# A DLRM tower on one core: inner units first, gather ids first in the queue, and the first layer's weight loaded in whole after the fourth field group's copies

## The chip, the core and the metric

The kernel runs on one core of a Trainium2 chip. Times are device microseconds (us) of one execution from its start to its end. A profiled execution gives in addition a trace: its span runs from the first to the last instruction, and times inside it are counted from the span's start. The engines are called PE (TensorE; PEld are its weight loads), DVE (VectorE), ACT (ScalarE), POOL (GpSimd) and SP (SyncE, which here only issues transfers). SPq, ACTq and POOLq are their instruction streams where they issue transfers.

## What is computed

For each of 512 samples 40 embedding rows of 32 numbers are picked by ids, each pair of fields i < j gives one number through a 32x32 matrix of its own, and the 780 numbers with 16 dense ones go through three layers:

```python
e = jnp.stack([tbl_0[ids[:, 0]], ..., tbl_39[ids[:, 39]]], axis=1)
iidx, jidx = jnp.triu_indices(40, k=1)
z = jnp.einsum('bpd,pde,bpe->bp', e[:, iidx, :], bilinear_matrices, e[:, jidx, :])
h = jnp.concatenate([z, dense_ctx], axis=1)
h = jnp.maximum(h @ W_top1 + b_top1, 0.0)
h = jnp.maximum(h @ W_top2 + b_top2, 0.0)
y = h @ W_top3
```

W_top1 is 796x512, W_top2 512x256, W_top3 256x1; all is float32.

## The kernel before

**Tiling.** Fields go in ten groups of four (`FIELD`), so that a group is a tile of 128 partitions (4 fields x 32 numbers) by 512 samples, `xt[:, t, :]`. Two neighbouring groups (0 and 1, 2 and 3, ...) are a couple. Four groups, 0, 1, 3 and 5 (`HOT_POS`), have small tables and are picked on the chip: DVE compares the ids with row numbers (`hot`, L428, and twice ACT instead, `BY_SCALAR`), and PE multiplies table pieces with these ones and zeros in 36 rounds of 12 matmuls (`pick`, L513; 8, 8, 10 and 10 rounds for the four groups). ACT makes the table pieces (`plane`, L354) and puts each finished group together out of PSUM (`rebuild`, L373 and L374), which `x_out` counts, two per group. The other six groups (2, 4, 6, 7, 8, 9) are gathered: POOL issues 96 indirect transfers (L281) once `ids_sb` has come, and DVE transposes each group's rows into `xt` (`turned`, L434), at the places in its program that `AFTER["turn"]` names.

**Units.** A unit (t, u) is one group against another: PE multiplies group u by the unit's matrices (4 matmuls in the program, L499) into one and a third of three PSUM slots, DVE multiplies the result with group t in two halves (L452, `prod_done` counts halves), and two units later PE sums it over partitions (L571, "sum"). A unit with t = u is an inner unit: it holds the pairs inside a group and those of the couple that are left, and DVE's partner is a mixture of the rows of both groups. That mixture is made by six transfers inside SBUF for each group g (`MIX`, L332, 64 to 192 KB each), issued by SP; DVE waits for all six (`mixed[g]`). SP issues them for g = 0, 1, 2, ... in turn and before each waits until groups g and g^1 are there (`x_there`: `x_out` for a picked group, `turned` for a gathered one). Group 2 is gathered and is the first to be transposed, group 3 is picked.

**Order.** `UNIT` lists the 50 units. For each couple come the units against earlier groups and then its two inner units. A line after the loop changes the first four, so that (2, 0), (2, 1), (0, 0), (1, 1) stand first and (3, 0), (3, 1), (2, 2), (3, 3) follow. Units 0 and 1 are multiplied while the last rounds of picking still run (`EARLY_UNIT`: before round 33 and after round 35).

**First layer.** The first layer runs beside the units, block by block of the sums (`L1_STEP`), half a step (4 matmuls, L469) after each unit from unit 6 on (`AFTER["l1"]`). The first of them waits for `w1_in`, a part of the first layer's weight (blocks 0 to 4, `W1_EARLY`, 1280 KB), which lies in the room of the tables of the picked groups. SP issues its load as soon as 16 rounds are done (L320, `picked(1)`), the rest of it (512 KB) and the second layer's weight (512 KB) after all 36 rounds, at `g == HEAD_AFTER` of the loop over g. ACT waits for the second layer's weight and the biases (`head_in`) before it takes the first layer's first result (L393).

All work on an engine runs in program order, and so does what one engine issues to its transfer queue; PE's order of matmuls is the list that `schedule()` makes: at each k unit k, sum k - 2, then the half step of the first layer.

Of the kernel before, what the change touches and what calls it, by code (L numbers as in the profile page):

```python
# [52 lines left out]
UNIT = []  # L53
for c in range(COUPLES):
    UNIT += [(t, u) for t in (2 * c, 2 * c + 1) for u in range(2 * c)] + [(2 * c, 2 * c), (2 * c + 1, 2 * c + 1)]

UNIT[0:4] = UNIT[2:4] + UNIT[0:2]

INNER_PLACE = [0, 1, 3, 2]
MIX_RING = 2  # L60

MIX = [(0, 0, DIM, False), (0, DIM, P, True), (1, 0, 2 * DIM, False), (1, 2 * DIM, P, True),
       (2, 0, 3 * DIM, False), (2, 3 * DIM, P, True)]
HEAD_AFTER = 2
W1_EARLY = 5


# [33 lines left out]

AFTER = {
    "l1": list(range(6, UNITS)),
    "turn": [0, 8, 18, 24, 32, 38],
}


# [27 lines left out]
def picked(o):  # L135

    return sum(HOT_ROWS[:o + 1])
# [7 lines left out]
def bass_dlrm_tower(nc, ids, rows, hot_ids, numbers, negatives, hot_tables, dense, mats, w1, b1, w2, b2, w3, select, out):  # L145
    steps = schedule()

    def x_there(engine, t):

        if t in HOT_POS:  # L150
            engine.wait_ge(x_out, 2 * HOT_POS.index(t) + 2)
        else:
            engine.wait_ge(turned, GATHER_POS.index(t) + 1)
# [4 lines left out]
    def mix_slot(g, s):  # L158

        return GROUPS + 3 * (g % (2 * MIX_RING)) + s if s < G - 1 else g ^ 1  # L160

    with ExitStack() as ctx:
        def sb(name, shape, dt=F32):
            return ctx.enter_context(nc.sbuf_tensor(name, shape, dt))
# [4 lines left out]
        def sem(name):  # L169
            return ctx.enter_context(nc.semaphore(name))  # L170

        ids_sb = sb("ids_sb", [P, 2, GATHERS * CHUNKS], I32)
# [26 lines left out]
        w1_sb = weight_cols[:, 0:BLOCKS * N1].rearrange("p (b n) -> p b n", b=BLOCKS)  # L199
# [33 lines left out]
        ids_in = sem("ids_in")  # L233
# [9 lines left out]
        w1_in = sem("w1_in")  # L243
# [6 lines left out]
        hot_used = sem("hot_used")  # L250
# [22 lines left out]
        @block.gpsimd  # L273
        def _(pool):
            pool.wait_ge(ids_in, 16)
            nc.gpsimd.tensor_tensor(row[:], ids_sb[:, 0, :], ids_sb[:, 1, :], ALU.add).then_inc(row_done, 1)
            pool.wait_ge(row_done, 1)
            for g in range(GATHERS):
                for c in range(CHUNKS):
                    n = g * CHUNKS + c  # L280
                    pool.indirect_dma_start(out=x_rows[:, g, c, :], out_offset=None, in_=rows,  # L281
                                            in_offset=bass.IndirectOffsetOnAxis(ap=row[:, n:n + 1], axis=0)
                                            ).then_inc(gathered[g], 16)
            for n, (b, m) in enumerate(L1_STEP):
                if b > 0:
                    pool.wait_ge(t_out, n + 1)
                    if b > 1:
                        pool.wait_ge(joined, L1_STEP.index((b - 1, m)) - M1 + 1)
                    nc.gpsimd.tensor_tensor(h1[:, m, :], part_sb[b][:, m * BATCH:(m + 1) * BATCH], h1[:, m, :],  # L289
                                            ALU.add).then_inc(joined, 1)  # L290

        @block.sync
        def _(sp):
            def load_mats(c):
                sp.dma_start(m_sb[:, MAT0[c]:MAT0[c + 1], :], mats[:, MAT0[c]:MAT0[c + 1], :]).then_inc(mats_in[c], 16)

            def load_hot_ids(o):
                sp.dma_start(hot_id[:, o, :], hot_ids[:, o, :]).then_inc(hot_id_in[o], 16)  # L298

            def load_tables(o):  # L300
                cols = slice(0, HOT_ROWS[o] * DIM)
                sp.dma_start(table[:, o, :, cols], hot_tables[:, o, :, cols]).then_inc(table_in[o], 16)

            load_hot_ids(0)
            sp.dma_start(ids_sb[:], ids).then_inc(ids_in, 16)  # L305
            load_tables(0)
            load_hot_ids(1)
            load_tables(1)
            load_hot_ids(2)
            load_tables(2)  # L310
            load_hot_ids(3)
            load_tables(3)
            for c in range(len(MAT_CHUNKS)):
                load_mats(c)
            sp.dma_start(b1_sb[:], b1).then_inc(head_in, 16)
            sp.dma_start(b2_sb[:], b2).then_inc(head_in, 16)
            sp.dma_start(w3_sb[:], w3).then_inc(head_in, 16)

            sp.wait_ge(hot_used, picked(1))
            sp.dma_start(w1_sb[:, 0:W1_EARLY, :], w1[:, 0:W1_EARLY, :]).then_inc(w1_in, 16)  # L320
            for g in range(GROUPS):
                if g == HEAD_AFTER:
                    sp.wait_ge(hot_used, len(ROUND))
                    sp.dma_start(w1_sb[:, W1_EARLY:, :], w1[:, W1_EARLY:, :]).then_inc(w1_rest_in, 16)
                    sp.dma_start(w2_sb[:], w2).then_inc(head_in, 16)
                if g >= 2 * MIX_RING:

                    sp.wait_ge(prod_done, 2 * UNIT.index((g - 2 * MIX_RING, g - 2 * MIX_RING)) + 2)
                x_there(sp, g)
                x_there(sp, g ^ 1)  # L330
                for part, p0, p1, own in MIX:
                    sp.dma_start(xt[p0:p1, mix_slot(g, part), :],  # L332
                                 xt[p0:p1, g if own else g ^ 1, :]).then_inc(mixed[g], 16)
            sp.wait_ge(y_out, 1)
            sp.dma_start(out.rearrange("(q b) o -> q (b o)", q=QUARTERS), y[0:P:DIM, :]).then_inc(stored, 16)
            sp.wait_ge(stored, 16)
# [126 lines left out]
        def _(pe):  # L463
# [16 lines left out]
            def first_steps(k):  # L480

                nonlocal chunks_seen
                t, u = UNIT[k]
                if MAT0[chunks_seen] <= k:
                    pe.wait_ge(mats_in[chunks_seen], 16)
                    chunks_seen += 1
                if all(w != u for _, w in UNIT[:k]):
                    x_there(pe, u)
                for s in range(G):
                    half = 2 * k + s // 2  # L490
                    slot = half % Y_SLOTS
                    place = INNER_PLACE[s] if t == u else s
                    if s % 2 == 0 and half >= Y_SLOTS:

                        pe.wait_ge(prod_done, half - Y_SLOTS + 1)
                    elif s % 2 == 0:
                        pe.wait_ge(x_out, 2 * half + 2)
                    rows = slice(s * DIM, (s + 1) * DIM)
                    last = nc.tensor.matmul(y_ps[:, 2 * slot + place % 2, :], m_sb[rows, k, :], xt[rows, u, :],  # L499
                                            start=True, stop=True)  # L500
                    if s % 2 == 1:
                        last.then_inc(y_done, 1)
# [176 lines left out]
```

## Time and profile before

| | us |
|---|---|
| median of 3 runs | 302.12 (301.92 to 303.04) |
| the profiled execution | 301.73 |
| its span | 299.9 |

The span falls in two parts. Up to about 158 us groups are picked: PE does its rounds quickly until 11 us, then almost at a standstill until 142 us, then quickly again. From there to 284 us the units run, and then the last block and the two last layers. To read the rows: the page gives each engine's busy time in 40 slices of 7.5 us, and below them the clock granted to TensorE in tenths. A row of the timeline is a run of like instructions: start, length from first start to last end, engine, line, operation, output<-inputs, how many, and in brackets how long the engine stood idle before it and what ended that.

### The profile page before, as it was taken

The page shows a single profiled execution, that of the slowest core. Times are in us where ns is not written, and L with a number is a line of the kernel's source. Part 1 is how long each engine was busy: PE and PEld are TensorE (multiplying, and loading weights), DVE is VectorE, ACT ScalarE, POOL GpSimd, SP SyncE. Part 2 cuts the span into 40 slices and gives each one's busy share as a digit, 9 for nine tenths or more (in the row PEclk, how much of TensorE's full clock was granted, in tenths as well). Part 3 has the DMA queues.
Part 4 walks back from the last instruction along what each step waited for, and adds up shares of the span by engine and source line. Part 5 has one row for each costly group of instructions (what it writes and reads, how often), then busy time and mean ns, then how long its engine had stood idle before and what let it go on. Part 6 is the DMA issues. An engine that isn't in the chain of part 4 may idle for free.

```text
span 299.9 us, 4043 instructions
## 1 busy us (share of the span) xinstructions
PE 202.6 (68%) x1726; PEld 61.1 (20%) x1726; DVE 148.9 (50%) x146; ACT 43.8 (15%) x58; POOL 116.6 (39%) x119
## 2 busy tenths in 40 slices
PE   6845432212212212215999999999999999999996
PEld 2211000000000000001543332233232323222231
DVE  3531100010000000011888999999999999999730
ACT  1910220000000000000742002011102020111132
POOL 2777777777777777700000000031322213131300
PEclk9995555555555555555899999999999999999999
DMA  7992001010000000000675715000051000600000
GB/s 216 410 410 60 11 13 15 13 13 13 13 13 13 13 13 13 13 3 0 196 193 168 189 55 157 2 0 2 2 171 43 0 2 10 185 19 3 2 0 0
DMA packets 12586, 20.02 MB, mean 67 GB/s; under 512 B 3716, under 2 KB 6664, under 8 KB 12440
## 3 DMA queue, kind: packets, MB, share of 16 engines
q1 hardware_dynamic: 9032, 18.10, 19.0%
q0 software_dynamic: 3072, 1.58, 3.4%
q8 instruction: 13, 0.21, 0.3%
q10 hardware_dynamic: 464, 0.09, 0.2%
q14 instruction: 5, 0.04, 0.0%
HBM read 11.89 MB, written 0.00 MB: 40 GB/s over the span
## 4 chain that ended last, share of the span: by engine, by line
PE 64%; issue 31%; DMA 2%; DVE 2%; ACT 1%; SPq 0%; DVEq 0%
PE y_ps L499 19%; PE y_ps L513 17%; PE z_ps L571 16%; PE t_ps L469 6%; PE y_ps L469 4%; DMA table<-hot_tables 2%; DVE prod L452 2%; PE t_ps L513 1%; PE z_ps L513 1%; ACT plane L354 0%; ACT hot_id L411 0%; PE t_ps L592 0%; SPq L305 0%; SPq L298 0%; ACT y L414 0%
## 5 line engine op out<-in xcount | busy, mean ns | idle before, releaser
L452 DVE TENSOR_TENSOR prod<-y_ps,xt 128x1024 f32<-128x1024 f32 x100 | 117.0, 1218 | 8.2 <-PE y_ps L499 4.1
L281 POOL DMA_INDIRECT x_rows<-rows,row x96 | 92.6, 964 | 29.2 <-issue 28.9
L428 DVE TENSOR_SCALAR hot<-hot_id,number 128x2048 bf16<-128x2048 int16 x34 | 24.4, 767 | 128.6 <-remote 116.1
L513 PE MATMUL y_ps<-hot,plane 128*32 128x512 bf16 x200 | 39.0, 446 | 63.1 <-issue 62.0
L499 PE MATMUL y_ps<-xt,m_sb 32*128 32x512 f32 x400 | 61.0, 640 | 0.0
L571 PE MATMUL z_ps<-prod,sel 128*32 128x512 f32 x400 | 53.2, 604 | 0.2 <-DVE prod L452 0.2
L289 POOL TENSOR_TENSOR hot_id<-hot,hot_id 128x512 f32<-128x512 f32 x8 | 10.2, 1278 | 95.0 <-ACT hot L397 95.0
L513 PE MATMUL y_ps<-hot,table 128*32 128x512 bf16 x100 | 22.0, 446 | 20.8 <-issue 19.4
L513 PEld LDWEIGHTS y_ps<-hot,plane 128*32 128x32 bf16 x200 | 10.3, 102 | 87.6 <-issue 84.5
L469 PE MATMUL t_ps<-z_t,table 128*32 128x256 f32 x352 | 27.1, 379 | 0.0
L499 PEld LDWEIGHTS y_ps<-xt,m_sb 32*128 32x128 f32 x400 | 18.6, 182 | 23.4 <-issue 12.0
L373 ACT ACTIVATE xt<-y_ps 128x512 bf16<-128x512 f32 x3 | 2.2, 748 | 124.8 <-PE y_ps L513 104.9
L469 PEld LDWEIGHTS t_ps<-z_t,table 128*32 128x32 f32 x352 | 11.4, 110 | 26.3 <-issue 26.3
L289 POOL TENSOR_TENSOR hot_id<-x_rows,hot_id 128x512 f32<-128x512 f32 x6 | 7.7, 1279 | 22.7 <-ACT x_rows L397 22.7
L571 PEld LDWEIGHTS z_ps<-prod,sel 128*32 128x32 f32 x400 | 8.0, 107 | 37.8 <-DVE prod L452 20.1
L513 PEld LDWEIGHTS y_ps<-hot,table 128*32 128x32 bf16 x100 | 5.5, 103 | 31.9 <-issue 29.5
L289 POOL TENSOR_TENSOR hot_id<-plane,hot_id 128x512 f32<-128x512 f32 x4 | 5.1, 1280 | 15.5 <-ACT plane L397 15.5
L354 ACT ACTIVATE plane<-table 128x512 bf16<-128x512 uint8 (+2 forms) x10 | 9.0, 960 | 4.5 <-DMA table<-hot_tables 4.5
L397 ACT ACTIVATE hot<-t_ps 128x512 f32<-128x512 f32 x8 | 4.8, 596 | 26.8 <-PE t_ps L469 26.8
L513 PE MATMUL y_ps<-z_t,table 128*32 128x512 bf16 x4 | 2.3, 586 | 8.9 <-issue 8.9
L469 PE MATMUL y_ps<-hot_id,w_sb 128*32 128x512 f32 x64 | 7.0, 592 | 0.0
L400 ACT ACTIVATE z_t<-z_ps 128x512 f32<-128x512 f32 x6 | 3.6, 597 | 23.7 <-PE z_ps L571 23.7
(39 smaller groups left out, 70.6 us busy)
## 6 DMA issues: line engine op xcount, KB each, us to landing
xt<-xt SPq DMA_DIRECT2D x20, 192.0 KB, 2.6
xt<-xt SPq DMA_DIRECT2D x20, 128.0 KB, 2.5
hot_id<-hot_ids SPq DMA_DIRECT2D x4, 512.0 KB, 4.2
x_rows<-rows,row POOLq DMA_INDIRECT x96
table<-hot_tables SPq DMA_DIRECT2D x2, 640.0 KB
table<-w SPq DMA_DIRECT2D x1, 1280.0 KB, 6.7
xt<-xt SPq DMA_DIRECT2D x20, 64.0 KB, 2.7
table<-hot_tables SPq DMA_DIRECT2D x2, 512.0 KB, 5.6
```

Of the source, the lines that this page charges most:

```text
L281: pool.indirect_dma_start(out=x_rows[:, g, c, :], out_offset=None, in_=rows, in_offset=bass.IndirectOffsetOnAxis(ap=row[:, n:n + 1], axis= ...
L289: nc.gpsimd.tensor_tensor(h1[:, m, :], part_sb[b][:, m * BATCH:(m + 1) * BATCH], h1[:, m, :], ALU.add).then_inc(joined, 1)
L354: nc.scalar.activation(plane[:, o % PIECE_RING, byte, :, cols], low_byte(table[:, o, :, :], byte)[:, :, cols], ACT.Copy, scale=256.0 if by ...
L373: nc.scalar.activation(halves(words, BF16)[:, :, 1], hot_bank(o, 0), ACT.Copy).then_inc(x_out, 1)
L397: nc.scalar.activation(part_sb[b][:, m * BATCH:(m + 1) * BATCH], t_ps[:], ACT.Copy).then_inc(t_out, 1)
L400: nc.scalar.activation(z_t[:, k, :], z_ps[:], ACT.Copy).then_inc(z_out, 1)
L428: nc.vector.tensor_scalar(ones(k).rearrange("p f b -> p (f b)"), hot_id[:, o, :], number[:, o, r:r + 1], None, ALU.is_equal).then_inc(hot_ ...
L452: nc.vector.tensor_tensor(prod[:, k % PROD_UNITS, 2 * half:2 * half + 2, :], y_ps[:, 2 * slot:2 * slot + 2, :], partners[half], ALU.mult). ...
L469: last = nc.tensor.matmul(bank[q * DIM:(q + 1) * DIM, :], weights[:, q * DIM:(q + 1) * DIM], columns, start=start, stop=stop, skip_group_c ...
L499: last = nc.tensor.matmul(y_ps[:, 2 * slot + place % 2, :], m_sb[rows, k, :], xt[rows, u, :], start=True, stop=True)
L513: done = nc.tensor.matmul(bank[f * DIM:(f + 1) * DIM, :], piece[:, f, r * DIM:(r + 1) * DIM], ones(j)[:, f, :], start=first, stop=last, sk ...
L571: last = nc.tensor.matmul(z_ps[s * DIM:(s + 1) * DIM, :], window, prod[:, k % PROD_UNITS, place, :], start=first, stop=(k == last_unit(b)) ...
```

## The change

Four things change. The line that put units (2, 0) and (2, 1) ahead of (0, 0) and (1, 1) goes, and with it the transposition of group 2 moves from ahead of unit 0 to ahead of unit 2 on DVE. The ids of the gathers are issued ahead of the first picked group's ids on SP. The load of the first layer's blocks 0 to 4 leaves its place behind round 16 and stands with the rest of that weight. And that place is at g = 4 of SP's loop, no longer at g = 2.

```diff
-UNIT[0:4] = UNIT[2:4] + UNIT[0:2]
-
 INNER_PLACE = [0, 1, 3, 2]
...
-HEAD_AFTER = 2
+HEAD_AFTER = 4
 W1_EARLY = 5
...
-    "turn": [0, 8, 18, 24, 32, 38],
+    "turn": [2, 8, 18, 24, 32, 38],
...
+            sp.dma_start(ids_sb[:], ids).then_inc(ids_in, 16)
             load_hot_ids(0)
-            sp.dma_start(ids_sb[:], ids).then_inc(ids_in, 16)
             load_tables(0)
...
-            sp.wait_ge(hot_used, picked(1))
-            sp.dma_start(w1_sb[:, 0:W1_EARLY, :], w1[:, 0:W1_EARLY, :]).then_inc(w1_in, 16)
             for g in range(GROUPS):
                 if g == HEAD_AFTER:
                     sp.wait_ge(hot_used, len(ROUND))
+                    sp.dma_start(w1_sb[:, 0:W1_EARLY, :], w1[:, 0:W1_EARLY, :]).then_inc(w1_in, 16)
                     sp.dma_start(w1_sb[:, W1_EARLY:, :], w1[:, W1_EARLY:, :]).then_inc(w1_rest_in, 16)
                     sp.dma_start(w2_sb[:], w2).then_inc(head_in, 16)
```

What stands in a row on SP from the end of its first loads on, before (the transfers xt<-xt are the copies for the mixtures, five rows a group; table<-w of 2560 columns is blocks 0 to 4 of the first layer's weight, of 1024 its rest, and w_sb<-w the second layer's):

```order
L317 DMA w_sb<-w 128x64
L320 DMA table<-w 128x2560 [waits hot_used]
L332 DMA xt<-xt 32x512 [waits x_out]
...
L332 DMA xt<-xt 32x512
L324 DMA table<-w 128x1024 [waits hot_used]
L325 DMA w_sb<-w 128x1024
L332 DMA xt<-xt 32x512 [waits x_out,turned]
L332 DMA xt<-xt 96x512
```

The same place in the changed kernel, with the two ends of the copies of groups 0 to 3:

```order
L315 DMA w_sb<-w 128x64
L329 DMA xt<-xt 32x512 [waits x_out]
...
L329 DMA xt<-xt 32x512 [waits x_out,turned]
...
L329 DMA xt<-xt 32x512 [waits turned,x_out]
...
L329 DMA xt<-xt 32x512
L320 DMA table<-w 128x2560 [waits hot_used]
L321 DMA table<-w 128x1024
L322 DMA w_sb<-w 128x1024
```

The 1280 KB stood ahead of the copies of group 0 and stand now behind those of group 3, of which the ones of group 2 wait for `turned`, the transposition of group 2.

What stands in a row on DVE from the last comparisons to unit 4, before:

```order
L428 TENSOR_SCALAR hot<-hot_id,number 128x2048 [waits hot_used] x8
L434 STREAM_TRANSPOSE xt<-x_rows 128x512 [waits gathered0]
L452 TENSOR_TENSOR prod<-y_ps,xt 128x1024 [waits y_done,turned]
L452 TENSOR_TENSOR prod<-y_ps,xt 128x1024 [waits y_done] x3
L452 TENSOR_TENSOR prod<-y_ps,xt 128x1024 [waits y_done,x_out,mixed0]
L452 TENSOR_TENSOR prod<-y_ps,xt 128x1024 [waits y_done]
L452 TENSOR_TENSOR prod<-y_ps,xt 128x1024 [waits y_done,x_out,mixed1]
L452 TENSOR_TENSOR prod<-y_ps,xt 128x1024 [waits y_done]
```

The same place in the changed kernel:

```order
L425 TENSOR_SCALAR hot<-hot_id,number 128x2048 [waits hot_used] x8
L449 TENSOR_TENSOR prod<-y_ps,xt 128x1024 [waits y_done,x_out,mixed0]
L449 TENSOR_TENSOR prod<-y_ps,xt 128x1024 [waits y_done]
L449 TENSOR_TENSOR prod<-y_ps,xt 128x1024 [waits y_done,x_out,mixed1]
L449 TENSOR_TENSOR prod<-y_ps,xt 128x1024 [waits y_done]
L431 STREAM_TRANSPOSE xt<-x_rows 128x512 [waits gathered0]
L449 TENSOR_TENSOR prod<-y_ps,xt 128x1024 [waits y_done,turned]
L449 TENSOR_TENSOR prod<-y_ps,xt 128x1024 [waits y_done] x3
```

The transposition moved behind four halves of products. PE's list of matmuls has the same rows in the same places in both kernels; the first layer's first half step stands behind unit 6 and sum 4 and waits for `w1_in` in both.

## Rows read from the trace of the kernel before

**Rows 1.** The page: PE and its granted clock by slices of 7.5 us.

```profile
PE   6845432212212212215999999999999999999996
...
PEclk9995555555555555555899999999999999999999
```

**Rows 2.** Timeline, the end of the slow stretch of the rounds on PE.

```profile
126.98 0.94 POOL L281 DMA_INDIRECT x_rows<-rows,row  x1 [0.30 <-issue]
...
129.05 0.59 PE L513 MATMUL y_ps<-hot,plane 128*32 128x512 bf16 x1 [2.21 <-issue]
...
141.68 1.45 PE L513 MATMUL y_ps<-z_t,plane 128*32 128x512 bf16 x8
```

**Rows 3.** Timeline of PE around the first layer's first half step (L469).

```profile
170.46 1.07 PE L571 MATMUL z_ps<-prod,sel 128*32 128x512 f32 x8
170.91 0.13 PEld L469 LDWEIGHTS t_ps<-z_t,table 128*32 128x32 f32 x4 [0.30 <-issue]
...
171.88 1.14 PE L499 MATMUL y_ps<-xt,m_sb 32*128 32x512 f32 x8
...
180.01 1.14 PE L499 MATMUL y_ps<-xt,m_sb 32*128 32x512 f32 x8
...
182.50 1.14 PE L499 MATMUL y_ps<-xt,m_sb 32*128 32x512 f32 x8
```

**Rows 4.** Timeline of SP's transfers, 144 to 182 us.

```profile
144.44 0.33 SPq L320 DMA_DIRECT2D table<-w  x1
...
145.88 8.21 SPq L332 DMA_DIRECT2D xt<-xt  x12
...
160.80 8.18 SPq L332 DMA_DIRECT2D xt<-xt  x12
...
176.27 6.17 SPq L332 DMA_DIRECT2D xt<-xt  x9
```

**Rows 5.** Timeline of DVE from the last comparisons to unit 8.

```profile
154.27 0.70 DVE L434 STREAM_TRANSPOSE xt<-x_rows 128x512 f32<-128x512 f32 x1
155.84 2.36 DVE L452 TENSOR_TENSOR prod<-y_ps,xt 128x1024 f32<-128x1024 f32 x2 [0.87 <-PE y_ps L499]
158.90 13.98 DVE L452 TENSOR_TENSOR prod<-y_ps,xt 128x1024 f32<-128x1024 f32 x12 [0.70 <-PE y_ps L499]
...
175.51 0.70 DVE L434 STREAM_TRANSPOSE xt<-x_rows 128x512 f32<-128x512 f32 x1
```

**Rows 6.** Transfers by size: how many, KB each, median us from issue to landing.

```profile
table<-w SPq DMA_DIRECT2D x1, 1280.0 KB, 6.7
xt<-xt SPq DMA_DIRECT2D x20, 64.0 KB, 2.7
table<-w SPq DMA_DIRECT2D x1, 512.0 KB, 3.9
...
ids_sb<-ids SPq DMA_DIRECT2D x1, 96.0 KB, 4.1
...
number<-numbers ACTq DMA_DIRECT2D x1, 20.0 KB, 4.3
```

**Rows 7.** Stretches: bounds, length, busy time by engine, granted clock (PEclk), DMA share, GB/s.

```profile
145.00:146.00 1.00, 1.00 (x20) 0.58 (x16) 0.55 (x2) 1.00 (x3) 0.00 (x0) 0.80 0.92 143
...
297.00:298.00 1.00, 0.42 (x8) 0.16 (x8) 0.00 (x0) 0.30 (x2) 0.00 (x0) 1.00 0.00 0
298.00:299.00 1.00, 0.00 (x0) 0.00 (x0) 0.00 (x0) 0.00 (x0) 0.00 (x0) 1.00 0.00 0
299.00:300.00 1.00, 0.00 (x0) 0.00 (x0) 0.00 (x0) 0.00 (x0) 0.00 (x0) 0.50 0.01 2
```

**Rows 8.** Timeline of the start: the ids' issue, what waits for them, the first pieces.

```profile
1.19 0.42 SPq L305 DMA_DIRECT2D ids_sb<-ids  x1
...
5.31 0.78 POOL L276 TENSOR_TENSOR row<-ids_sb 128x96 int32<-128x96 int32 x1 [4.87 <-DMA ids_sb<-ids]
...
7.31 2.19 ACT L354 ACTIVATE plane<-table 128x512 bf16<-128x512 uint8 x4 [3.88 <-DMA table<-hot_tables]
```

## The prediction, made before the changed kernel ran

> **What bounds the kernel now.** I read the slices of the page first. PE is busy nine tenths of nearly every slice from 142.5 us on, and two or three tenths of most slices between 22 and 135 us, at half clock [rows 1]. So the time is two stretches in a row: the rounds of picking, which end at about 158 us, and then the units and layers, in which PE is the engine that always has work. The timeline of the first stretch shows PE nearly at a standstill: single matmuls, 2.8 us from one to the next, with nothing in the profile that they wait for ("issue"), while POOL issues gathers 1.25 us apart. The last gather is issued at 126.98 us, PE goes on at its slow pace and is free only at 141.68 us [rows 2]. Third comes the timeline around unit 6, where the first layer begins: PE takes its first weights for it at 170.91 us with only 0.30 us of idle time before, and from unit 10 (180.01) to unit 11 (182.50) a unit, a sum and half a step of the layer take 2.49 us [rows 3]. PE sets the pace there, so whatever holds PE at that place holds the end. DVE is the bound for a short while before: 12 halves of products without a gap from 158.90 us, 13.98 / 12 = 1.165 us each [rows 5].
>
> **The first layer's weight.** This is the part that decides. Before, its 1280 KB were issued at 144.44 us [rows 4] and took 6.7 us to land [rows 6]: in place at 151.1, 20 us before PE wanted them. In the changed kernel they stand behind the copies of groups 0 to 3. When are they issued? The copies of groups 0 and 1 begin at 145.88 as before, since they wait for ACT's rebuild of group 1, which the change doesn't move, and 12 of them take 8.21 us of SP's time [rows 4]. Those of group 2 wait for its transposition on DVE, and that now stands behind the four halves of units 0 and 1. DVE starts the two halves of unit 0 at 155.84 and those of unit 1 at 158.90, both times released by PE [rows 5], whose rows don't move; so the fourth half ends at 158.90 + 2 x 1.165 = 161.23, and the transposition (0.70 us) at 161.93. SP reacts in 0.06 us (175.51 + 0.70 = 176.21 for the next transposition, first copy after it 176.27) [rows 4, 5]. Twelve copies take 8.2 us more: 170.2. There the weight is issued, and with 6.7 us it lands at 176.9. PE wants it at 170.91, and 0.7 us later with the transposition in DVE's full stretch: 171.6. So PE stands for some 5.3 us, and what follows is 176.9 - 170.91 = **6.0 us** late. The delay of 0.7 us lies inside these 6.0 and isn't counted again. Nothing catches it up: PE is in order, each unit, sum and half step behind the wait queues behind it, DVE runs out of products within two units, and ACT and POOL only see results later.
>
> The Trainium skill ("DMA: Bandwidth & Descriptors", section "Anatomy of one DMA — SWDGE (gpsimd) path") fits one DMA of the other path as 2.0 us + bytes / 436e3; for 1280 KB that is, as an estimate from the page, 5.0 us, and by it PE would be held 1.7 us less and the forecast be 307.7. The row's 6.7 us is on this very queue and for this very transfer, so the sum goes by the row.
>
> **What the stall gives back.** From unit 7 (171.88) to unit 11 (182.50) PE takes 10.62 us for four units [rows 3], against 4 x 2.49 = 9.96 at its own pace: DVE, with another transposition at 175.51 [rows 5], still holds it up. After a stall DVE has nothing outstanding, and this falls away: **-0.6 us**.
>
> **The clock.** At the end of the trace PE's last work lies in the stretch 297 to 298, the clock is full until 299 and half from there [rows 7]. So it falls after one to two us with nothing to do, and a stall of 5.3 us will nearly surely show it. Its way back is seen once: PE is free again at 141.68 at half clock [rows 1, 2], and the stretch 145 to 146 has a mean of 0.80, so full clock from 145.4 [rows 7]: 3.7 us at 1.2 instead of 2.4 GHz, of which half is lost. The units' matmuls are limited by columns as the rounds' are: **+1.9 us**, between 0 (it doesn't fall) and 1.9.
>
> **The ids first.** They are issued at 1.19 now, 0.45 us behind the first picked ids, land after 4.1 us, and POOL begins at 5.31 [rows 6, 8]. Issued at the very start they would land after 2.7 us if they behaved as a 64 KB copy in a quiet queue, 1.9 us sooner than now, or after 4.3 us as the `number` transfer, which goes out at that moment in the same crowd, 0.3 us sooner [rows 6]. I take the latter. What is a sooner start of the gathers worth? Probably nothing: if the slow stretch of PE belongs to the gathers, it begins and ends sooner by the same time, and the rounds that PE loses ahead of it at full pace it makes good behind it at full pace. **0 us**, between -1.9 (only the end moves) and +0.5 (only the beginning moves). The first picked ids come half a us later, but PE starts with the table, which ACT also waits for until 7.31 [rows 8], and its place behind the same bytes is unchanged.
>
> **Inner units first.** Same instructions, same durations. DVE now needs the mixtures of group 0 at 155.84 and of group 1 at 158.90. Their last copies are issued by 150.0 and 154.1 and a copy lands in about 2.7 us [rows 4, 6]; they no longer queue behind 1280 KB. Hidden, with 3 and 2 us to spare: **0**. If that cover went, each us of lateness would cost a us. The mixture of group 3 lands by 173, and its unit 7 is behind the stall.
>
> **Second layer's weight.** It lands last of three, 1024 KB behind the first: from the two rows of `table<-w`, 768 KB more take 2.8 us, so 3.7 us more, at 180.6. ACT needs it, with the biases, before it hands over the first result. PE's half steps 0 and 1 with unit 7 and sum 5 between take until about 179.8 at full clock, later at half, and PE wants the result back two us after. **0**, up to +0.8 if the queue is slower.
>
> **Sum.** 299.9 + 6.0 - 0.6 + 1.9 = 307.2 us of span. The profiled execution took 301.73 for a span of 299.9, and the median is 302.12, so 2.2 us go on top: **309.4 us**, 2.4% slower.
>
> **Rivals.**
> (a) The stall comes, the clock stays up. For it: after 299 is the only clean fall in the trace. Against: 5.3 us is well over what was enough there. 307.5 us.
> (b) PE is held twice, by the weight and then by the second layer's weight in ACT's wait, or the landing is slower with group 3's copies still in the engines: 1.5 to 3 us more, 311 to 312.4. The three loads together are 2304 KB in one piece, which no row shows.
> (c) The stall doesn't come: SP's copies and the weight together would have to take 9.6 us instead of 14.9 after the transposition. No row is near that. Then 0.7 us of transposition less the 0.3 us of earlier ids: 302.5, no change.
> (d) Faster. PE gets free 14.7 us after the last gather's issue [rows 2]. If that lag is a backlog that builds up at the start, when gathers meet the flood of loads, an earlier start ahead of the flood could take much of it away, and all later work with it. From 9 us of the lag on, this beats the stall; with all but 2 us of it gone the time is 309.4 - 12.7 = 296.7. Against it: the start moves by 0.3 to 1.9 us only, and PE's pace is steady for 100 us after the flood.
>
> **Chances.** Forecast 0.66, (a) 0.14, (b) 0.08, (c) 0.05, (d) 0.07. The range takes in (a), with the ids' -1.9 and some of the page's shorter landing below, and most of (b) above: 304.8 to 311.9. Half a per cent, about what a measurement of this kernel can tell from no change, is 1.5 us: faster 0.07, within 0.05, slower 0.88.
>
> **What would show it.** In the trace after: SP's big load issued near 170, PE's first L466 weights (the same step, by its new line number) idle for about 5 us "<- DMA", the granted clock at half for some 4 us from about 175 or 177, then unit after unit at 2.5 us, and 8.2 us for each dozen of copies. The products of units 0 and 1 should be released by PE, not by a transfer. The forecast is wrong if PE is free of its slow stretch at another time than 141.7, give or take one us, if the transposition ends well ahead of 161.9, or if the load lands faster than in 6 us.

## The result: the changed kernel is 2.0% slower

| | before | changed |
|---|---|---|
| median, us (10 executions each) | 302.02 | 308.25 |
| all executions | 300.48 to 303.04 | 305.9 to 309.32 |
| span of the profiled execution | 299.9 | 306.1 |

The ratio is 1.0196, with a 95% interval of 1.0165 to 1.0227. The forecast was 309.4 in a range of 304.8 to 311.9, 2.4% slower. In later comparisons, on other chips, executions of one and the same kernel lay up to 7 us apart, and intervals leave out what lies over 1.5% above a kernel's fastest. In the two short executions that were traced the difference lies ahead of unit 0, in how many matmuls PE got through in the slow stretch. So, where a run is about the second stretch, I also read its trace from unit 0's first matmul to the end of the span. In the kernel before that matmul is this one, and 299.9 - 154.60 = 145.3 us are left:

```profile
154.60 1.14 PE L499 MATMUL y_ps<-xt,m_sb 32*128 32x512 f32 x8
```

**Where the time went.** First the timeline of the changed kernel around the load and the first half step of the first layer. SP's transfers:

```profile
146.01 23.65 SPq L329 DMA_DIRECT2D xt<-xt  x24
169.70 0.58 SPq L320 DMA_DIRECT2D table<-w  x1
```

DVE, from unit 0 on:

```profile
155.43 2.35 DVE L449 TENSOR_TENSOR prod<-y_ps,xt 128x1024 f32<-128x1024 f32 x2 [1.50 <-PE y_ps L496]
...
158.56 2.35 DVE L449 TENSOR_TENSOR prod<-y_ps,xt 128x1024 f32<-128x1024 f32 x2 [0.77 <-PE y_ps L496]
...
160.83 0.70 DVE L431 STREAM_TRANSPOSE xt<-x_rows 128x512 f32<-128x512 f32 x1
...
179.44 2.36 DVE L449 TENSOR_TENSOR prod<-y_ps,xt 128x1024 f32<-128x1024 f32 x2 [6.28 <-PE y_ps L496]
```

And PE:

```profile
154.16 1.14 PE L496 MATMUL y_ps<-xt,m_sb 32*128 32x512 f32 x8
...
170.73 1.06 PE L568 MATMUL z_ps<-prod,sel 128*32 128x512 f32 x8
...
176.13 0.20 PEld L466 LDWEIGHTS t_ps<-z_t,table 128*32 128x32 f32 x8 [5.25 <-DMA table<-w]
176.13 1.08 PE L466 MATMUL t_ps<-z_t,table 128*32 128x256 f32 x8 [4.34 <-DMA table<-w]
177.14 0.52 PEld L496 LDWEIGHTS y_ps<-xt,m_sb 32*128 32x128 f32 x8 [0.81 <-issue]
```

The products of units 0 and 1 are released by PE and by no copy; the transposition follows them; SP issues 24 copies in one stretch with the wait for the transposition in its middle; the load goes out at 169.70 and PE stands until it has landed, 6.4 us later: 5.25 us from one weight load of PE to the next. DVE runs dry for 6.28 us. Against [rows 3] the first weights for the layer come at 176.13 and not at 170.91: 5.2 us of the 6.2 us between the spans.

The other 1.0 us is what the clock costs, less what PE gains elsewhere. Stretches of the changed kernel (bounds, length, busy time of PE, PEld, DVE, ACT, POOL, granted clock, DMA share, GB/s):

```profile
172.00:173.00 1.00, 0.00 (x0) 0.00 (x0) 1.00 (x2) 0.00 (x0) 0.00 (x0) 1.00 0.86 348
173.00:174.00 1.00, 0.00 (x0) 0.00 (x0) 0.16 (x1) 0.00 (x0) 0.00 (x0) 0.81 1.05 430
174.00:175.00 1.00, 0.00 (x0) 0.00 (x0) 0.00 (x0) 0.00 (x0) 0.00 (x0) 0.50 0.86 344
...
179.00:180.00 1.00, 1.00 (x8) 0.20 (x8) 0.56 (x1) 0.00 (x0) 0.00 (x0) 0.50 0.00 0
180.00:181.00 1.00, 1.00 (x16) 0.32 (x8) 1.00 (x2) 0.00 (x0) 0.00 (x0) 0.77 0.00 0
181.00:182.00 1.00, 1.00 (x16) 0.31 (x8) 1.00 (x2) 0.65 (x1) 0.00 (x0) 1.00 0.00 0
```

A mean of 0.81 puts the fall at 173.6, 1.8 us after PE's last matmul, and 0.77 puts the return at 180.5. PE works from 176.1 to 180.5 at 1.2 instead of 2.4 GHz: 4.3 us, of which half, 2.2 us, would be lost if PE had work without a gap. From the first half step to the end of the span the changed kernel takes 306.1 - 176.13 = 130.0 us, the one before 299.9 - 170.91 = 129.0.

**The first stretch.** The ids landed after 2.0 us instead of 4.1, and the first gather went out 2.9 us sooner than in the kernel before. PE's slow stretch ended 3.2 us sooner as well (138.51, was 141.68 [rows 2]); but unit 0 begins at 154.16, only 0.44 us sooner than its 154.60. From unit 0 to the end the changed kernel takes 151.9 us, 6.6 more than before.

### The profile page after: what moved, and what is told of

Same layout as the page of the kernel before. It is cut to its first block, busy times and chain, and to the rows that moved or that the text cites. A ratio compares the mean times of both kernels' runs of the same rounds, so it can differ in the third digit from the quotient of the medians.

```text
span 306.1 us, 4043 instructions
## 1 busy us (share of the span) xinstructions
PE 204.3 (67%) x1726; PEld 60.5 (20%) x1726; DVE 149.0 (49%) x146; ACT 43.8 (14%) x58; POOL 115.7 (38%) x119
## 4 chain that ended last, share of the span: by engine, by line
PE 59%; issue 31%; DMA 3%; DVE 3%; SPq 3%; ACT 0%; DVEq 0%
PE y_ps L496 16%; PE y_ps L510 16%; PE z_ps L568 14%; PE t_ps L466 6%; PE y_ps L466 4%; SPq L329 2%; DVE prod L449 2%; DMA table<-w 2%; DMA hot_id<-hot_ids 1%; PE t_ps L510 1%; PE z_ps L510 1%; DVE hot L425 1%; DVE xt L431 0%; ACT hot_id L408 0%; PE t_ps L589 0%
## 5 line engine op out<-in xcount | busy, mean ns | idle before, releaser
L449 DVE TENSOR_TENSOR prod<-y_ps,xt 128x1024 f32<-128x1024 f32 x100 | 117.1, 1218 | 14.7 <-PE y_ps L496 10.6
L510 PE MATMUL y_ps<-hot,plane 128*32 128x512 bf16 x200 | 36.2, 457 | 63.1 <-issue 62.7
L496 PE MATMUL y_ps<-xt,m_sb 32*128 32x512 f32 x400 | 62.2, 649 | 0.0
L568 PE MATMUL z_ps<-prod,sel 128*32 128x512 f32 x400 | 53.9, 611 | 0.2 <-DVE prod L449 0.2
L510 PE MATMUL y_ps<-hot,table 128*32 128x512 bf16 x100 | 20.9, 445 | 29.9 <-issue 29.4
L510 PEld LDWEIGHTS y_ps<-hot,plane 128*32 128x32 bf16 x200 | 9.0, 103 | 86.5 <-issue 84.1
L510 PEld LDWEIGHTS y_ps<-hot,table 128*32 128x32 bf16 x100 | 4.5, 101 | 43.0 <-issue 40.2
L394 ACT ACTIVATE x_rows<-t_ps 128x512 f32<-128x512 f32 x6 | 3.6, 596 | 22.4 <-PE t_ps L466 22.4
```

The source lines that it names most:

```text
L394: nc.scalar.activation(part_sb[b][:, m * BATCH:(m + 1) * BATCH], t_ps[:], ACT.Copy).then_inc(t_out, 1)
L449: nc.vector.tensor_tensor(prod[:, k % PROD_UNITS, 2 * half:2 * half + 2, :], y_ps[:, 2 * slot:2 * slot + 2, :], partners[half], ALU.mult). ...
L510: done = nc.tensor.matmul(bank[f * DIM:(f + 1) * DIM, :], piece[:, f, r * DIM:(r + 1) * DIM], ones(j)[:, f, :], start=first, stop=last, sk ...
L568: last = nc.tensor.matmul(z_ps[s * DIM:(s + 1) * DIM, :], window, prod[:, k % PROD_UNITS, place, :], start=first, stop=(k == last_unit(b)) ...
```

## Experiments

The kernels with the load early, the load late, the transposition early and the ids first ran on one chip with the kernel before (median 300.57). PE busy in the wait and the gathers after 16 and after all rounds ran on another (302.21), the gathers after 26 and after 31 rounds and half the gathers on a third (300.08), the two repeats on a fourth (299.97). The expectations are in us beside the 302.1 of the kernel before, so what they say against it is what to compare.

**The load back in its early place.**

```diff
+            sp.wait_ge(hot_used, picked(1))
+            sp.dma_start(w1_sb[:, 0:W1_EARLY, :], w1[:, 0:W1_EARLY, :]).then_inc(w1_in, 16)
             for g in range(GROUPS):
                 if g == HEAD_AFTER:
                     sp.wait_ge(hot_used, len(ROUND))
-                    sp.dma_start(w1_sb[:, 0:W1_EARLY, :], w1[:, 0:W1_EARLY, :]).then_inc(w1_in, 16)
...
-HEAD_AFTER = 4
+HEAD_AFTER = 2
```

> The changed kernel with the first layer's big load (1280 KB) back in its early place behind round 16, and the other weights back at g = 2; inner units and ids stay first. Theory (the lateness is PE's wait for this load): the wait is gone, what is left is 0.7 us for the transposition in DVE's full stretch less the 0.4 us that the first stretch ended sooner: 302.4 us, between 301.8 and 303.0. Rival (the order of the units costs: products wait for the copies of groups 0 and 1, which queue behind 1280 KB again, or the moved transposition costs more than itself): 304 to 308 us.

Median 301.08 us (295.36 to 302.25), 0.5 us over the kernel before. The interval, 0.9867 [0.9828, 0.9906], rests on the four shortest of its twelve executions and says nothing about the load. The profiled execution (span 293.9) is one of the four, so I read it from unit 0:

```profile
147.87 1.14 PE L497 MATMUL y_ps<-xt,m_sb 32*128 32x512 f32 x8
...
165.33 0.61 PE L467 MATMUL t_ps<-z_t,table 128*32 128x256 f32 x8
```

From there to the end it takes 293.9 - 147.87 = 146.0 us, against 145.3 before and 151.9 in the changed kernel. PE doesn't wait for the load, and what is left of the change is 0.7 us, the transposition's own length in DVE's full stretch, as expected. So the large part isn't there without the late load. The rival, that the order of the units costs, is out.

**The load late, and nothing else.**

```diff
-            sp.wait_ge(hot_used, picked(1))
-            sp.dma_start(w1_sb[:, 0:W1_EARLY, :], w1[:, 0:W1_EARLY, :]).then_inc(w1_in, 16)
...
-HEAD_AFTER = 2
+HEAD_AFTER = 4
...
                     sp.wait_ge(hot_used, len(ROUND))
+                    sp.dma_start(w1_sb[:, 0:W1_EARLY, :], w1[:, 0:W1_EARLY, :]).then_inc(w1_in, 16)
```

> The kernel before with nothing but the weight loads moved behind the copies of group 3. Theory (it takes the late transposition too, since the copies of group 2 wait for it): the transposition is done at 155, copies run from 145.9 to 154.1 and from 155.0 to 163.2, the load is issued at 163.2 and lands at 169.8, ahead of PE's 170.9: 302.0 us, between 301.5 and 303. Rival (the move behind the copies alone makes the wait): 306 to 308 us.

Median 299.61 us (297.17 to 303.5), ratio 0.9966 [0.9934, 0.9998]. SP's load, and PE's unit 0 and first half step:

```profile
154.34 1.14 PE L498 MATMUL y_ps<-xt,m_sb 32*128 32x512 f32 x8
...
162.34 1.44 SPq L322 DMA_DIRECT2D table<-w  x1
...
171.53 0.64 PE L468 MATMUL t_ps<-z_t,table 128*32 128x256 f32 x8 [0.26 <-DMA z_t<-dense]
```

The load is issued at 162.34, 0.9 us sooner than I said, lands 7.1 us later at 169.4, and PE doesn't wait for it. It waits for something that I hadn't on the list: the four small `dense` transfers that ACT issues from 165.0 on. That they are late because the three weights are in the DMA engines at the same time fits, but no run separates it. The wait is 0.3 us. From unit 0 (154.34) to the end of the span (300.1) it takes 145.8 us, 0.5 more than before and 6.1 less than the changed kernel. The median, 1.0 us below the kernel before, lies under the expectation, which was no change; the rival's 4 us and more are out.

**The transposition early, all else as changed.**

```diff
-    "turn": [2, 8, 18, 24, 32, 38],
+    "turn": [0, 8, 18, 24, 32, 38],
```

> The changed kernel with the transposition of group 2 back ahead of unit 0 and all else as changed. Theory: SP is not held before the copies of group 2, the load is issued 7 us sooner, near 163, and lands near 169.5, before PE wants it: no wait, no fall of the clock: 301.6 us, between 300.9 and 302.3. Rival (the load behind the copies is late in any case): 304 to 308 us.

Median 300.34 us (295.17 to 302.36), 0.2 us below the kernel before: one number of the table takes the 6 us away.

```profile
154.55 1.14 PE L496 MATMUL y_ps<-xt,m_sb 32*128 32x512 f32 x8
...
162.90 1.66 SPq L320 DMA_DIRECT2D table<-w  x1
...
171.94 0.64 PE L466 MATMUL t_ps<-z_t,table 128*32 128x256 f32 x8 [0.50 <-DMA z_t<-dense]
```

The load goes out 6.8 us sooner than in the changed kernel and lands after 7.5 us, at 170.4, 0.9 us later than I said; what PE waits for is `dense` again. From unit 0 to the end (span 300.6) it takes 146.1 us, against 151.9 in the changed kernel. So neither part makes the wait alone: the load behind the copies costs no wait for it while the transposition stands first, and the late transposition costs 0.7 us while the load stands first (previous run but one). Together they are a chain: DVE's products, the transposition, SP's copies, the load, PE.

**The ids first, and nothing else.**

```diff
-            load_hot_ids(0)
             sp.dma_start(ids_sb[:], ids).then_inc(ids_in, 16)
+            load_hot_ids(0)
```

> The kernel before with nothing but the gathers' ids issued first. Theory (PE's slow stretch begins and ends sooner by the same 3 us, and the rounds lost ahead of it are made good behind it): 301.6 us, between 301.0 and 302.2. Rival (PE's earlier freedom is kept): 299 us. Second rival (the first comparisons start later and that costs): 302.5 us.

Median 299.19 us of six, in two groups: 294.21 and 294.84, and 298.52 to 300.95; the interval of the three shortest is 0.9857 [0.9781, 0.9933]. That fits neither my theory nor a rival, so it ran again beside the changed kernel:

> The kernel before with the ids first, once more, beside the changed kernel on one chip. Theory (ids first open a second course of the first stretch in some executions): two groups of times again, near 294.5 and 300, so that the run as a whole is 0.99 to 1.00 times before. Rival (the short times belonged to that one chip): all between 299 and 302.5.

Median 300.3 us of twelve (297.31 to 301.1), ratio 1.0037 [0.9995, 1.0079], and here the kernel before had executions down to 296.16. The two groups didn't come again: eleven of the twelve lie between 299 and 301.1, nearly as the rival said. So the short times aren't a property of the ids' place; taken together ids first shows no gain that can be told from none. What sets the short execution of ids first apart can be seen in its trace. Matmuls that PE passed from the first gather on (count behind the first busy time), in the first 20 us and in the rest up to its freedom, in the kernel before:

```profile
6.38:26.38 20.00, 12.46 (x124) 3.87 (x123) 7.72 (x11) 8.09 (x8) 15.72 (x15) 0.90 0.90 342
26.38:141.68 115.30, 30.03 (x59) 5.35 (x58) 3.85 (x5) 3.59 (x4) 76.87 (x81) 0.50 0.08 12
```

in the changed one:

```profile
3.49:23.49 20.00, 12.66 (x92) 4.03 (x90) 6.78 (x9) 8.09 (x8) 15.43 (x16) 0.83 1.03 390
23.49:138.51 115.02, 29.33 (x52) 5.00 (x53) 3.24 (x4) 0.00 (x0) 76.73 (x81) 0.50 0.08 12
```

and in the short execution of ids first:

```profile
3.63:23.63 20.00, 15.42 (x142) 5.20 (x141) 9.25 (x13) 8.09 (x8) 15.88 (x14) 1.00 1.02 387
23.63:138.83 115.20, 37.76 (x136) 7.37 (x132) 7.76 (x10) 11.08 (x10) 80.39 (x82) 0.53 0.17 37
```

The stretch has the same length in all three, 135 us. But PE passes 183, 144 and 278 matmuls in it; of the rounds' own, without those on zeros that PE does at the very start, it's 181, 134 and 268. The changed kernel's stretch ends 3.2 us sooner and PE has some 45 matmuls more to make good (four rounds, 2.6 us at full pace), which is why so little of the 3.2 us arrives at unit 0. That difference is regular: in the first 20 us PE passes 80 to 92 matmuls in the five traces of ordinary executions that issue the ids first (the changed kernel, its repeat, the transposition early, PE busy, the ids first again), and 122 to 124 in the three that issue them second (the kernel before, the load late, half the gathers). PE's first round starts between 6.9 and 7.5 us in all of them, so an earlier first gather leaves PE less time at full pace. The short executions are another matter: 142 here, 147 in the run with the load early. Why these pass so many stays open.

**The changed kernel once more, beside it.**

> The changed kernel once more, on the chip of the next run. Theory: the wait of 5 us is there in every execution, 1.020 times before. Where an execution has the shorter first stretch that some with ids first had (about 294.5 against 300 us there), it comes out near 302 instead of 308, since the wait hangs on the copies, which move along with the end of the rounds. Rival (the shorter first stretch needs the old order of the units or the early weight): no execution below 305.

Median 306.85 us (303.21 to 307.81), ratio 1.022 [1.0135, 1.0305]; its trace has the same wait, 4.79 us:

```profile
152.68 1.14 PE L496 MATMUL y_ps<-xt,m_sb 32*128 32x512 f32 x8
...
175.11 1.08 PE L466 MATMUL t_ps<-z_t,table 128*32 128x256 f32 x8 [4.79 <-DMA table<-w]
```

Its fastest, 303.21, stands over the fastest of before (296.16) as the medians do, so short executions seem to come in the changed kernel too, though none was traced; the rival, no execution below 305, falls with two below it. The trace also shows how far the reading from unit 0 can be trusted: 305.8 - 152.68 = 153.1 us here and 151.9 in the first trace. The clock fell at 174.1, 3.8 us after PE's last matmul, came back at 181.0, and unit 7 with its sum and half step took 4.7 us and not 4.1. The kernel before and the two traces with nothing but the ids first agree in 145.3.

**PE busy in the wait.**

```diff
                         if n == 0:
-                            pe.wait_ge(w1_in, 16)
                             pe.wait_ge(x_out, 2 * HOTS)
+                            filler = hot[:, 0, 0, :]
+                            for _ in range(20):
+                                nc.tensor.matmul(t_ps[:], filler[:, 0:P], filler[:, 0:BATCH], start=True, stop=True)
+                            pe.wait_ge(w1_in, 16)
```

> The changed kernel with 20 matmuls of 512 columns on data of no use (the ring of ones and zeros) on PE ahead of its wait for the load, into the PSUM bank that is free there, so that PE is busy in most of the 5 us. Theory (the clock's fall costs 2.2 us of the lateness, the wait the rest): the wait ends at the same time, the clock stays full, 306.1 us, between 305.4 and 306.8. Rival (PE is ahead of DVE after a wait in any case, so that the half clock is hidden): 308 us as the changed kernel.

Median 307.15 us (306.07 to 308.81), 1.0177 times before [1.0142, 1.0211]; against the changed kernel's 1.0196 the intervals overlap. The trace tells more:

```profile
153.75 1.14 PE L496 MATMUL y_ps<-xt,m_sb 32*128 32x512 f32 x8
...
171.54 4.26 PE L544 MATMUL t_ps<-hot 128*128 128x512 bf16 x19 [0.16 <-issue]
176.20 0.64 PE L466 MATMUL t_ps<-z_t,table 128*32 128x256 f32 x8 [0.39 <-DMA table<-w]
```

The clock is full in every stretch from 170 to 181, the wait ends at 176.20, and from there to the end (span 304.8) it takes 128.6 us, 1.4 us less than the changed kernel and not 2.2 (its repeat took 130.7). Unit by unit it can be told where that comes from. Units 8 and 11 in the kernel before (unit 11 is in [rows 3]), in the changed one and here:

```profile
174.38 1.26 PE L499 MATMUL y_ps<-xt,m_sb 32*128 32x512 f32 x8
```

```profile
181.20 1.14 PE L496 MATMUL y_ps<-xt,m_sb 32*128 32x512 f32 x8
...
188.71 1.14 PE L496 MATMUL y_ps<-xt,m_sb 32*128 32x512 f32 x8
```

```profile
179.27 1.26 PE L496 MATMUL y_ps<-xt,m_sb 32*128 32x512 f32 x8
...
187.39 1.14 PE L496 MATMUL y_ps<-xt,m_sb 32*128 32x512 f32 x8
```

| us | before | changed | PE busy in the wait |
|---|---|---|---|
| first half step's weights to unit 8 | 3.47 | 5.07 | 3.07 |
| unit 8 to unit 11 | 8.12 | 7.51 | 8.12 |
| unit 11 to the end | 117.4 | 117.4 | 117.4 |

At half clock PE loses 2.0 us up to unit 8 and then gets 0.6 back, since DVE caught up meanwhile. At full clock it gets nothing back: DVE had run dry here too (5.37 us), and units 8 to 11 take 8.12 us as before. The 0.4 us in the first row come with any wait: before, the first weights were loaded while PE was still at the sum ahead. So my theory had the gross loss nearly right and its effect too large, and the rival, that it is all hidden, had the smaller part right.

**What is the slow stretch?** Three kernels start the gathers later.

```diff
             pool.wait_ge(row_done, 1)
+            pool.wait_ge(hot_used, picked(1))
```

> The kernel before with POOL waiting for round 16 before its first gather, some 11 us later than now. Theory (PE's slow stretch belongs to the gathers and holds a fixed number of PE's instructions, so that moving it moves no work): it begins and ends 11 us later, PE has 16 rounds done before, time 302 us, between 300 and 304. Rival (only its end moves): 313 us.

Median 304.95 us (301.64 to 305.76), 1.0091 [1.0059, 1.0123]: 2.7 us more for gathers 13 us later, just over the 2 us that my range allowed. (The trace is of the shortest execution, 301.64.) "Only the end moves" is out, but the move isn't quite free either. The first gather and PE's first rounds at its own pace again:

```profile
19.38 1.24 POOL L282 DMA_INDIRECT x_rows<-rows,row  x1 [13.38 <-PE y_ps L514]
```

```profile
151.19 2.01 PE L514 MATMUL z_ps<-hot,table 128*32 128x512 bf16 x3 [1.51 <-issue]
153.99 2.44 PE L514 MATMUL t_ps<-hot,plane 128*32 128x512 bf16 x8 [0.79 <-issue]
```

153.99 - 19.38 = 134.6 us, as before to within one of PE's slow steps of 1.4 us. The same wait for all rounds (`len(ROUND)`) in the changed kernel:

> The changed kernel with POOL waiting for all 36 rounds before its first gather. Theory as in the run with 16 rounds: the rounds end near 33 us at full pace, then 130 us of slow stretch, in which PE still passes some 250 instructions; these are now units and sums (32 instructions each, 2.07 us at full pace) and no rounds (24 instructions, 0.65 us), so 8 units are done in it and 15 us of the total fall away; the load and its wait lie inside it: 287 us, between 283 and 292. Rival (the stretch costs the same whatever PE does in it, or grows with fp32 matmuls): 300 to 308 us. Second rival (only the end moves): 325 us.

Median 300.05 us (298.94 to 300.35), ratio 0.9926 [0.9900, 0.9952]: faster than both kernels, but by 2 and 8 us and not by 15 and 21. That is in the range of the rival that the stretch costs the same whatever PE does in it. The stretch is where I put it, the first gather at 34.95 and PE back at a steady pace near 169. But PE passes only 94 matmuls in it:

```profile
34.95:54.95 20.00, 2.71 (x18) 0.46 (x12) 0.60 (x1) 0.48 (x1) 15.29 (x16) 0.66 0.09 13
54.95:169.00 114.05, 28.39 (x76) 6.26 (x76) 11.46 (x10) 0.60 (x1) 75.65 (x80) 0.50 0.18 47
```

The step that failed is "a fixed number of instructions". In the first 20 us, in which PE passes most, it had nothing to do, because it stood for group 2's gathers (20.60 us, "<- DVE prod"). And later it isn't PE alone that is held:

```profile
69.08 2.08 PE L497 MATMUL y_ps<-xt,m_sb 32*128 32x512 f32 x4
...
88.65 1.23 DVE L450 TENSOR_TENSOR prod<-y_ps,xt 128x1024 f32<-128x1024 f32 x1 [9.25 <-remote]
90.02 2.07 PE L497 MATMUL y_ps<-xt,m_sb 32*128 32x512 f32 x4 [6.62 <-issue]
122.25 1.23 DVE L450 TENSOR_TENSOR prod<-y_ps,xt 128x1024 f32<-128x1024 f32 x1 [32.38 <-issue]
123.53 2.08 PE L497 MATMUL y_ps<-xt,m_sb 32*128 32x512 f32 x4 [31.43 <-issue]
```

The first row is the half of a unit that DVE multiplies at 122.25: it lay in PSUM from 71.2 on, DVE was done with the half before at 89.88, and still it starts 32 us later with nothing in the profile that it waits for. PE's next half needs the slot that this product frees, and starts right behind its end, at 123.53, as it does at 90.02. So in this kernel PE stands for DVE, and its count of matmuls isn't a measure of its own pace. The expectations for the next two kernels leave this out; they let some rounds into these first 20 us, with the load early:

```diff
             pool.wait_ge(row_done, 1)
+            pool.wait_ge(hot_used, 26)
```

> The changed kernel with the weight's load early (as in the run e1) and POOL waiting for round 26 before its first gather. Theory: PE is free again 135 us after the first gather wherever that is, and passes some 190 to 240 matmuls in between, most of them at its beginning. The first gather is at about 26.5, PE free at 161; between lie 10 rounds (120 matmuls) while group 2 is gathered, and some five units (16 matmuls each) at the slow pace: 292.5 us, between 289 and 297. Rival (few units pass, as in the run with all 36 rounds first, since the pace is slow from the first gather on): 299 to 303 us.

Median 300.81 us (299.66 to 301.92), ratio 1.003 [1.0003, 1.0056]. The ten rounds pass as hoped, but then PE passes 56 matmuls in 114 us and not the 80 of five units, and the time is the rival's (299 to 303 us):

```profile
26.70:46.70 20.00, 11.17 (x120) 3.66 (x112) 6.83 (x8) 1.27 (x3) 15.73 (x15) 0.81 0.35 78
46.70:161.00 114.30, 19.92 (x56) 3.88 (x56) 7.65 (x7) 1.92 (x3) 77.10 (x82) 0.50 0.16 35
```

That is what it passes there in the kernel before (59), where these are rounds; here they are units, some three and a half with their sums, and DVE starts single products 32 us after the one before here too. With 31 rounds first:

> As the run with 26 rounds, but with 31. Theory: first gather near 30.5, PE free near 165; five rounds and units 0 and 1 fill the quick beginning only in part, because PE then waits for group 2 (20 us after the first gather): 295 us, between 291 and 299, slower than with 26 rounds. Rival (the later the better): faster than with 26 rounds.

Median 302.02 us (300.62 to 304.41), ratio 1.0073 [1.0038, 1.0107]. Slower than with 26, as expected, though the two intervals overlap, and both times well above my numbers. Why the run with all 36 is better than both stays open; it differs in the place of the load too, so the three are no clean series.

**Half the gathers** (the second half of each group's samples is left out and stands at zero).

```diff
+            nc.gpsimd.memset(x_rows[:, :, CHUNKS // 2:, :], 0.0).then_inc(row_done, 1)
...
-                for c in range(CHUNKS):
+                for c in range(CHUNKS // 2):
```

> The kernel before with 48 gathers instead of 96 (the second half of each group's samples is left out and stands at zero). Theory (the slow stretch is as long as the gathers are many, 1.41 us each): PE is free 67 us after the first gather, near 75 instead of 142, and the time is 236 us, between 231 and 241. Rival (the stretch has another cause, such as the first loads or PE's instruction stream): its end stays near 142 and the time near 300, or moves by some other amount than half.

236.12 us, one execution, within 0.2 us of the expectation. The first gather and, from the last gather's issue (67.25 too) on, PE:

```profile
6.40 1.24 POOL L282 DMA_INDIRECT x_rows<-rows,row  x1 [0.28 <-POOL row L277]
```

```profile
67.25 0.59 PE L514 MATMUL y_ps<-hot,plane 128*32 128x512 bf16 x1 [2.21 <-issue]
...
74.25 0.63 PE L514 MATMUL y_ps<-hot,plane 128*32 128x512 bf16 x4 [1.49 <-issue]
```

74.25 - 6.40 = 67.85 us for 48 gathers, 135.3 for 96: 1.41 us each in both, while POOL issues one each 1.25 us. The length of the slow stretch goes with the number of gathers.

## Why the prediction was right

**The place of the cause.** Right: PE's wait for the load was there, was called by its name, and the three runs that undo or isolate a part show that it comes of the load and the transposition together, as the sum had it. The rise was forecast as 7.3 us and measured as 6.2; the terms that follow say what of this was understood and what was luck.

**The wait's size.** Forecast 6.0 us, measured 5.2. The issue was 0.5 us sooner than said (169.70; 0.4 of it since units 0 and 1 came sooner), and the landing took 6.4 us and not 6.7. The Trainium skill ("DMA: Bandwidth & Descriptors", section "Anatomy of one DMA — SWDGE (gpsimd) path") gives, as an estimate by its fit for the other path, 5.0 us for a transfer of this size. Here it took 6.2 to 7.5 us in eight traces in which no gathers ran beside it, so the row was the better guide.

**The clock and what is given back.** Forecast +1.9 and -0.6, together 1.3; measured 1.0 together. The half clock lasted 4.3 us and not 3.7, and cost 2.0 us of PE's time, so that term was right. The give-back was 0.6 as forecast, but not for the reason given. The sum said that after a stall DVE has nothing outstanding and no longer holds PE up. In the run with PE busy in the wait DVE had nothing outstanding either, and units 7 to 11 took 187.39 - 176.77 = 10.6 us, the same as before: the stall alone gives nothing back. DVE caught up because PE ran at half clock. That the number agrees is luck. A term of -0.4 us was missing, the first weights that a wait no longer lets PE load behind the sum. So the clock's fall is worth 1.4 us, and rival (a), the clock stays up, would have given 1.4 us less and not 1.9. The prediction also took from the one fall it had seen that one to two us without work are enough; here it was 1.8 us and in the repeat 3.8, so no fixed time can be read from it.

**The ids.** The row that I chose for their landing, `number`, was the wrong one of two: they landed in 2.0 us, even below the quiet copy's 2.7 (and `number` itself landed in 2.2 this time). So the first gather went out 2.9 us sooner and not 0.3, and PE was free at 138.51, outside the 141.7 give or take one us that the prediction had named as a sign of being wrong. That sign was badly chosen: the argument beside it, that rounds lost ahead of the stretch are made good behind it, means that an earlier end needn't shorten anything, and it held for the most part. 0.44 us of 2.9 arrived. It doesn't hold one for one in every execution, because how many matmuls PE passes inside the stretch isn't fixed.

**Inner units and mixtures.** Right: 0 for the copies. The transposition's 0.7 us, inside the wait here, shows in the run with the load early.

**Second layer's weight.** No second wait in the changed kernel: ACT takes the first result at 181.35, right behind PE's half step. The load was there well ahead of the 180.6 that the sum said, since DMA traffic ends between 177 and 178. Small `dense` transfers, which weren't in my sum, held PE for 0.3 and 0.5 us in the two runs in which the load was late and the transposition early.

**Rival (d)**, the backlog that an earlier start takes away: PE is free 14.7 us after the last of 96 gathers is issued and 7.0 us after the last of 48. So the lag grows with every gather, by 1.41 - 1.25 us, and isn't built up at the start; an earlier start can't remove it.

## What to carry to other kernels

Before a transfer is moved behind others in a queue, follow what the ones ahead wait for, back through the engines: here a number in DVE's table of transpositions, over two hundred lines away from SP's queue, decided over 6 us. A wait on the engine that sets the pace costs its own length and something for the clock, but less than the clock's gross loss (1.4 of 2.0 us here) when another engine is close behind and catches up meanwhile. And in a kernel whose parts shift between executions, measure from a landmark inside the trace to the end, and repeat it: three traces agreed in 145.3 us, two of the changed kernel were 1.2 us apart.

## What the runs showed of the hardware that I had not expected

PE nearly stands still for 1.41 us per indirect gather, counted from the first gather, wherever the gathers are put (134.6 to 135.3 us for 96 of them in eight traces, 67.85 us for 48), although none of its matmuls waits for one by the profile. In the kernel before PE passes 124 matmuls in the first 20 us and after that about one in 2 us. In the other kernels and executions it's 18 to 150 in the first 20 us, 18 where PE mostly has to wait for another engine. PE isn't the only one held: with the gathers after all rounds DVE starts a product 32 us after the one before, with its inputs long there. By what path the gathers hold the engines wasn't settled. Starting them after all rounds gave the only version with the full work all of whose executions (298.94 to 300.35) lie below all those of the kernel before beside it (300.83 to 303.26), 0.9926 of before.
